# Another order of the joined cross-attention, routing and shared-expert stage, with the next half's score maxima taken behind the residual

**Profiler page.** The page is one execution under the profiler, slowest core; times in us unless marked ns, Lnnn a source line. Parts: engine busy times, 40 slices in busy tenths (PEclk is TensorE's granted clock), DMA queues, the critical chain, the costliest instruction groups (busy, mean ns, idle before and its releaser), DMA issues.

```text
span 986.2 us, 28477 instructions
## 1 busy us (share of the span) xinstructions
PE 835.6 (85%) x10852; PEld 561.1 (57%) x10852; DVE 655.1 (66%) x1552; ACT 445.4 (45%) x755; POOL 328.4 (33%) x338
## 2 busy tenths in 40 slices
PE   2989989999999989998997787878786499999991
PEld 1645445555555555555555565656553389888881
DVE  6657677777777777777753467676757267666661
ACT  0322235555555555555564243535352155555551
POOL 5110001111111111111112232656567247667666
PEclk9999999999999999999999586878797699999996
DMA  5599541212213131312000330414246656676652
GB/s 165 170 189 202 146 131 36 72 46 61 56 42 76 31 75 38 76 33 65 4 4 18 110 105 23 130 56 156 72 162 162 175 111 108 103 119 112 105 87 22
DMA packets 96515, 90.07 MB, mean 91 GB/s; under 512 B 13283, under 2 KB 87984, under 8 KB 96256
## 3 DMA queue, kind: packets, MB, share of 16 engines
q1 hardware_dynamic: 79744, 70.89, 27.3%
q0 software_dynamic: 16640, 17.36, 10.2%
HBM read 46.93 MB, written 38.65 MB: 87 GB/s over the span
## 4 chain that ended last, share of the span: by engine, by line
PE 48%; DVE 21%; DMA 11%; issue 11%; POOL 5%; ACT 2%; POOLq 1%; SPq 1%; ACTq 0%; DVEq 0%
DVE mx L787 11%; PE banks L1414 10%; PE banks L1364 5%; PE banks L1340 5%; PE banks L1599 4%; POOL y L551 3%; PE banks L1329 3%; DMA y<-xn,blk_rows 2%; DMA y<-xn,w_raw 2%; PE banks L1365 2%; PE banks L1550 2%; PE banks L1360 2%; PE banks L1387 2%; PE banks L1442 2%; DMA y<-s_h,w_raw 2%
## 5 line engine op out<-in xcount | busy, mean ns | idle before, releaser
L787 DVE TENSOR_REDUCE mx<-banks 128x1 f32<-128x320 f32 (+2 forms) x576 | 279.5, 523 | 105.4 <-PE banks L1365 65.0
L1166 ACT ACTIVATE probs<-banks 128x640 f32<-128x640 f32 (+1 forms) x288 | 207.9, 775 | 177.9 <-PE banks L1395 157.4
L1414 PE MATMUL banks<-probs,v 128*32 128x128 f32 (+2 forms) x3840 | 128.9, 269 | 0.3
L1662 PE MATMUL banks<-xT,w_hi 128*128 128x256 f16 x640 | 112.5, 274 | 2.2 <-issue 2.0
L1414 PEld LDWEIGHTS banks<-probs,v 128*32 128x32 f32 x3840 | 90.0, 109 | 26.8 <-issue 4.5
L439 POOL TENSOR_TENSOR x_rows<-x_rows,att 128x256 f32<-128x256 f32 x32 | 23.1, 722 | 226.6 <-DVE att L830 226.6
L1364 PE MATMUL banks<-k_stack,q_stack 128*64 128x128 f16 x768 | 86.7, 237 | 11.8 <-DVE mx L787 1.9
L1365 PE MATMUL banks<-k_stack,q_stack 128*64 128x192 f16 (+1 forms) x768 | 86.7, 244 | 1.7 <-issue 1.7
L1662 PE MATMUL banks<-xT,w_lo 128*128 128x256 f16 x320 | 87.7, 274 | 0.0
L432 POOL DMA_DIRECT2D q_stack<-mT x64 | 32.0, 505 | 153.0 <-DVE mT L807 152.8
L1364 PEld LDWEIGHTS banks<-k_stack,q_stack 128*64 128x64 f16 x768 | 41.5, 107 | 70.1 <-DVE mx L787 39.3
(11 more groups left out here) (206 smaller groups left out, 1692.6 us busy)
## 6 DMA issues: line engine op xcount, KB each, us to landing
w_raw<-in_w_all SPq DMA_DIRECT2D x9, 768.0 KB, 6.2
blk_rows<-slots SPq DMA_DIRECT2D x20, 265.0 KB, 3.2
w_raw<-slots SPq DMA_DIRECT2D x20, 265.0 KB, 3.3
k_stack<-qk_parts SPq DMA_DIRECT2D x72, 64.0 KB, 2.2
q_stack<-qk_parts SPq DMA_DIRECT2D x72, 64.0 KB, 2.3
v_rows<-v_out SPq DMA_DIRECT2D x16, 272.0 KB, 4.6
v<-v_rows SPq DMA_DIRECT2D x8, 544.0 KB, 4.5
v<-v_rows SPq DMA_DIRECT2D x16, 272.0 KB, 5.9
```

Source lines behind the costliest of these rows:

```text
L787: nc.vector.tensor_reduce(mx[:, pair, col:col + 1], WORK[r][:, 0:width], AX.X, ALU.max).then_inc(work_used[r], 1)
L1166: nc.scalar.activation(probs[q % 3][:, 2 * p:2 * p + 2, 0:width], ST[p][:, :, 0:width], ACT.Exp, scale=SCALE).then_inc(exped[p], 1)
L1414: last = nc.tensor.matmul(PO[32 * k:32 * k + 32, bank, at:at + tokens.stop - tokens.start], V[hf][:, which, key_tile, h * VW:h * VW + 32], ...
L1662: last = nc.tensor.matmul(ps[:, base + r, GROUP * m:GROUP * m + GROUP], w[:, e, which, c, P * m:P * m + P], (x_lo if lo else x_hi)[r][:, c ...
```

**Starting point.**

| what | before |
| --- | --- |
| median of 3 runs | 982.69 us |
| profiled execution | 987.9 us, span 986.2 us |
| TensorE busy, share of the span | 835.6 us, 85% |
| VectorE busy | 655.1 us, 66% |
| ScalarE busy | 445.4 us, 45% |
| GpSimd busy | 328.4 us, 33% |
| 604 to 655 us (two halves): TensorE, VectorE, GpSimd busy | 41.81, 36.07, 25.86 us |
| the same stretch: granted TensorE clock | 0.80 |
| 604 to 706 us (four halves): VectorE's wait for the ScalarE cast (L923) | 5.9 us |
| 630 us: matmuls of the scores' bias (L1545), then of the scores (L1550) | 0.71, 1.94 us |
| turn of a half (L1525) at 583 and 621 us | 0.87, 1.08 us |
| residual of a half on VectorE (L964 x4) | 1.66 us |
| GpSimd's scatters from 739.87 us to the end of the stage | one each 1.28 us as a rule, 0.3 us idle between |
| last slots written, last scatter issued | 749.4 us, 772.1 us |

**Reference program.**

```python
x = x + attn(layernorm(x), ...)          # 16 heads of 16, block-sparse in blocks of 64
x = x + xattn(layernorm(x), ctx, ...)    # 77 context keys, one head of 256
x = x + ffn(layernorm(x), ...)

# xattn
q = query @ Wq + bq; k = ctx @ Wk + bk; v = ctx @ Wv + bv
out = softmax(q @ k.T) @ v
# ffn
scores = softmax(xt @ gate_w.T)                     # 8 experts
top_vals, top_idx = top_k(scores, 2)
combine = sum(one_hot(top_idx, 8) * top_vals[..., None], axis=1)
for each expert: y += combine_e * ((silu(xt @ W1 + B1) * (xt @ W3 + B3)) @ W2 + B2)
z = (silu(xt @ sw1 + sb1) * (xt @ sw3 + sb3)) @ sw2 + sb2      # the shared expert
return y + z
```

**Change tried.** On TensorE the down projection of the shared expert moves to the next step, behind the scores; the first up projection, the turn of the next half, the second up projection, ranks and router logits now stand ahead of the value matmuls. The ranks move from bank 3 to bank 0, behind the logits, and into the odd steps. On VectorE the maxima of the next half's scores (`maxima`) come directly behind the residual; `shared_y` is one half later, the low part of the weights, the kept logits and the slots are elsewhere in the step, and `route_logits` stays at its end. ScalarE's copies change places with the SiLU; stores of finished tokens move with `shared_y`.

```diff
--- before.py
+++ after.py
@@ -66,7 +66,7 @@
 CAP = BATCH * TOKENS + GROUP
 BLOCKS = -(-(BATCH * TOKENS * TOP_K // GROUP + EXPERTS - 1) // 4) * 4
 LIST_BLOCKS = BATCH * TOKENS // GROUP
-RANKS_AT = 0
+RANKS_AT = 320 + HALF * EXPERTS
 COUNTS_AT = RANKS_AT + TILES * EXPERTS
 ID_COL, GATE_COL = DIM, DIM + 1
 ROW = GATE_COL + EXPERTS
@@ -682,8 +682,8 @@
                 if n < EXPERTS - 1:
                     sp.wait_ge(low_made, n + 1)
                     load_weights(n + 2, n % 2)
-                if n >= LAG + 2 and n % 2 == 0:
-                    store_base((n - LAG) // 2 - 1)
+                if n >= LAG + 3 and n % 2 == 1:
+                    store_base((n - LAG - 3) // 2)
 
             sp.wait_ge(tails_ready, 1)
             for e in range(EXPERTS):
@@ -699,7 +699,7 @@
             sp.wait_ge(low_made, EXPERTS + 1)
             for k in range(BUFS):
                 load_expert(Block(0, k))
-            for b in range((HALVES - LAG) // 2 - 1, BATCH):
+            for b in range((HALVES - LAG - 4) // 2 + 1, BATCH):
                 store_base(b)
             for quad in range(1, BLOCKS // BUFS):
                 for k in range(BUFS):
@@ -935,26 +935,36 @@
                                                           in1=tiles[:, 2 * j:2 * j + 2, :], op0=ALU.mult, op1=ALU.add)
                 last.then_inc(sy_kept, 1)
 
+            def maxima(n):
+                dve.wait_ge(cs_made, n + 1)
+                nc.vector.tensor_reduce(neg_max[:], ps[:, 0, 0:HALF * KEYS].rearrange("p (t k) -> p t k", k=KEYS), AX.X, ALU.max,
+                                        negate=True).then_inc(neg_ready, 1)
+
             def step(b, s, inner=False):
                 n = halves_at(b, s)
                 last = not inner and s == 1
                 m = n - LAG
-                dve.wait_ge(cs_made, n + 1)
-                nc.vector.tensor_reduce(neg_max[:], ps[:, 0, 0:HALF * KEYS].rearrange("p (t k) -> p t k", k=KEYS), AX.X, ALU.max,
-                                        negate=True).then_inc(neg_ready, 1)
-                if n >= 3 and n % 2 == 1:
-                    route_ranks(n // 2 - 1)
+                if n == 0:
+                    maxima(0)
                 if n >= 1:
                     norm3(n - 1, b - (1 - s), 1 - s)
+                if m >= 1:
+                    shared_y(m - 1)
                 if not last:
                     tile_moments(n + 1, stats, stat2, var2, mv2)
+                if n >= 1:
+                    low_part(n - 1, 1 - n % 2)
                 if n == 0:
                     dve.wait_ge(ff_bias_in, 48)
                     nc.vector.tensor_scalar(b3_sb[:], b3_sb[:], W_SCALE, None, ALU.mult)
+                if not last:
+                    norm(n + 1, mv2, rs2, rstd2, xn2, [(turned2, n + 1)], xn2_ready)
                 if m >= 0:
                     shared_h(m)
-                if not last:
-                    norm(n + 1, mv2, rs2, rstd2, xn2, [(turned2, n + 1)], xn2_ready)
+                if n >= 1:
+                    keep_logits(n - 1)
+                if n >= 3 and n % 2 == 1:
+                    route_ranks(n // 2 - 1)
                 dve.wait_ge(cp_ready, n + 1)
                 nc.vector.reciprocal(row_rec[:], row_sum[:]).then_inc(rec_ready, 1)
                 dve.wait_ge(rec_ready, n + 1)
@@ -964,19 +974,16 @@
                     lastx = nc.vector.scalar_tensor_tensor(out=tile_, in0=ps[:, 4 + t // 2, 256 * (t % 2):256 * (t % 2) + 256],
                                                            scalar=row_rec[:, t:t + 1], in1=tile_, op0=ALU.mult, op1=ALU.add)
                 lastx.then_inc(x2_ready, 1)
+                if not last:
+                    maxima(n + 1)
                 if m >= 0:
                     shared_h_low(m)
                 wait_apart(dve, x2_ready, n + 1)
                 tile_moments(n, stats3, stat3, var3, mv3)
                 if n >= 1:
-                    keep_logits(n - 1)
                     shared_x_low(n - 1)
                 if n >= 2 and n % 2 == 0:
                     route_logits(n // 2 - 1)
-                if n < HALVES:
-                    low_part(n, n % 2)
-                if m >= 0:
-                    shared_y(m)
 
             def norm3(n, b, s):
 
@@ -1037,9 +1044,9 @@
 
                 of = slice(TILES * part, TILES * part + TILES)
                 dve.wait_ge(ranked, part + 1)
-                link(nc.vector.tensor_tensor(t8a[:], ps[:, 3, RANKS_AT:RANKS_AT + TILES * EXPERTS].rearrange("p (t e) -> p t e", e=EXPERTS),
+                link(nc.vector.tensor_tensor(t8a[:], ps[:, 0, RANKS_AT:RANKS_AT + TILES * EXPERTS].rearrange("p (t e) -> p t e", e=EXPERTS),
                                              per_tile(next_at[:]), ALU.add))
-                link(nc.vector.tensor_tensor(next_at[:], next_at[:], ps[:, 3, COUNTS_AT:COUNTS_AT + EXPERTS], ALU.add))
+                link(nc.vector.tensor_tensor(next_at[:], next_at[:], ps[:, 0, COUNTS_AT:COUNTS_AT + EXPERTS], ALU.add))
                 for k in range(TOP_K):
                     link(nc.vector.tensor_tensor(t8b[:], t8a[:], oh[k][:], ALU.mult))
                     link(nc.vector.tensor_reduce(slot_f[:, k, of], t8b[:], AX.X, ALU.add))
@@ -1053,11 +1060,13 @@
 
             each_half(dve, step)
             norm3(HALVES - 1, BATCH - 1, 1)
+            shared_y(HALVES - 3)
+            low_part(EXPERTS - 1, 1)
             shared_h(HALVES - 2)
             keep_logits(HALVES - 1)
+            route_logits(BATCH - 1)
             shared_h_low(HALVES - 2)
             shared_x_low(HALVES - 1)
-            route_logits(BATCH - 1)
             route_ranks(BATCH - 1)
             shared_y(HALVES - 2)
 
@@ -1209,10 +1218,10 @@
                 lastp.then_inc(cp_ready, 1)
                 act.wait_ge(cp_turned, n + 1)
                 nc.scalar.copy(cpT[:], ps[:, 3, :]).then_inc(cpT_copied, 1)
+                if not first:
+                    copy_xT(n - 1, 1 - s, turned3, 1, xT3, [(sx_lo_made, n - 1)] if n > 1 else [], xT3_copied)
                 if n - LAG >= 0:
                     shared_sil(n - LAG)
-                if not first:
-                    copy_xT(n - 1, 1 - s, turned3, 1, xT3, [(sx_lo_made, n - 1)] if n > 1 else [], xT3_copied)
                 if not last:
 
                     copy_xT(n + 1, 1 - s, turned2, 1, xT2[1 - s], [], xT2_copied)
@@ -1249,11 +1258,11 @@
                 nc.scalar.activation(gate_probs[:], logits[:], ACT.Exp).then_inc(exp_done, 1)
 
             each_half(act, step)
+            copy_xT(HALVES - 1, 1, turned3, 1, xT3, [(sx_lo_made, HALVES - 1)], xT3_copied)
             shared_sil(HALVES - 2)
-            copy_xT(HALVES - 1, 1, turned3, 1, xT3, [(sx_lo_made, HALVES - 1)], xT3_copied)
             shared_h_high(HALVES - 2)
+            gate_exp(BATCH - 1)
             shared_x_high(HALVES - 1)
-            gate_exp(BATCH - 1)
             split_weights(EXPERTS, 0, EXPERTS // 2 + 1)
             shared_sil(HALVES - 1)
             shared_h_high(HALVES - 1)
@@ -1540,7 +1549,8 @@
                 first, last_ = not inner and s == 0, not inner and s == 1
                 pe.wait_ge(xT2_copied, n + 1)
                 if not first:
-                    pe.wait_ge(lg_kept, n - 1) if not isinstance(n, int) else need(pe, lg_kept, n - 1)
+                    need(pe, lg_kept, n - 1)
+                    need(pe, ids_ready, (n - 2) // 2)
 
                 nc.tensor.matmul(ps[:, 0, 0:HALF * KEYS].rearrange("p (t k) -> p t k", k=KEYS), ones[:],
                                  g0[:, bass.ds(KEYS * b, KEYS)].unsqueeze(1).broadcast_to([1, HALF, KEYS]), start=True, stop=True)
@@ -1550,36 +1560,34 @@
                         last = nc.tensor.matmul(S, xT2[s][:, c, P * t:P * t + P], G[:, c, bass.ds(KEYS * b, KEYS)], start=False,
                                                 stop=(c == CHUNKS - 1), skip_group_check=True)
                 last.then_inc(cs_made, 1)
-                if n - LAG >= 0:
-                    shared_up(n - LAG, 0)
+                if n - LAG >= 1:
+                    shared_down(n - LAG - 1)
                 if first:
                     pe.wait_ge(pads, 2)
                 pe.wait_ge(cp_ready, n + 1)
-                if n >= 3 and n % 2 == 1:
-                    pe.wait_ge(ids_ready, n // 2)
                 for t in range(HALF):
                     last = nc.tensor.transpose(ps[:, 3, P * t:P * t + P], cp[:, t, :], ident[:])
                 last.then_inc(cp_turned, 1)
                 if not first:
-                    pe.wait_ge(xT2_copied, n + 1)
                     turn(n - 1, xn3[1 - s], 1, xn3_ready, xT3_copied, turned3)
                 if n - LAG >= 0:
+                    shared_up(n - LAG, 0)
+                if not first:
+                    pe.wait_ge(xT3_copied, n)
+                if not last_:
+                    turn(n + 1, xn2, 1, xn2_ready, xT2_copied, turned2)
+                if n - LAG >= 0:
                     shared_up(n - LAG, 1)
+                if n >= 3 and n % 2 == 1:
```

(24 more changed lines are left out.)

**After the run.** The kernel now needs 4.5% more time.

The changed kernel takes 1029.12 us (median of 4 runs, 1026.88 to 1029.45) against 984.28 us of the kernel before on the same chip: ratio 1.0449, 95% interval 1.0418 to 1.0481. It is 45 us slower, outside the forecast range of 977 to 1003.

What follows compares the result with a forecast made beforehand. VectorE's waits were taken to decide the joined stage, its work unchanged: 2 to 3 us gained in six halves, given back at the start, plus 5 us for GpSimd's queue and 4 for TensorE's lower level: 990 us, range 977 to 1003.

Steps and rivals of the forecast that it cites:

- The waits for TensorE come out nearly even: Joined stage, VectorE per half: new waits sum to 6.1 us against 6.4 before; 2 to 3 us gained over six halves.
- Logits and values: Joined stage, TensorE: router logits (1.9) and value matmuls (1.8) behind the second up projection, about 1.4 us less VectorE work meanwhile.
- the scores 1.0, where it was 1.2: Joined stage: scores, 2.7 us with their bias at the faster level, cost 1.2 us beyond the residual's 1.7.
- The second up projection behind the turn: Joined stage, TensorE: it stands behind the next half's turn, 0.9 + 2.6 us after the norm.
- VectorE's work per half is the same: Joined stage: VectorE's work, about 18 us per half, is the same before and after, so only its waits count.
- GpSimd's queue delays the inverse deviation: Joined stage: eight dispatches and the bias add push the next inverse deviation about 2.5 us in two halves, +5 us.
- At the start the first two residuals come 2 us later each: Start of the joined stage: the first two residuals come 2 us later each, giving back the 2 to 3 us gained.
- TensorE's lower level costs 4 us on top: Joined stage: TensorE still has idle stretches, so some path matmuls run at the lower level, +4 us.
- The end gains nothing: End of the joined stage: earlier routing gains nothing, as GpSimd's dispatches were already back to back there.
- the case of 976 us for the other side: Joined stage: TensorE stays at the faster level, GpSimd doesn't collide, last routing comes 4 us earlier: 976 us; no separate chance.

**Why the prediction was wrong.**

**The main cause.** The change made the kernel 45 us slower, and about half of that, 21 to 24 us, is GpSimd between VectorE's moments (mean and variance) and its norm. VectorE now makes the moments of a half and, one operation later, wants the inverse deviation that GpSimd makes from them. With the inverse deviations left out (VectorE multiplied by the variance), the changed kernel fell from 1029.1 to 1004.5 us while the kernel before, at 986.3 us in those runs, took 983.3 without them. In the profiled executions of the changed kernel this took 8.6 us off the stretch from the first to the fourth residual (a residual is the addition of the cross attention to one half), 9.1 us off the next four halves (to the eighth residual; "the four halves" from here on) and 5.2 us off the part from the eighth residual to the last scatter. In the four halves VectorE no longer waited 10.9 us for GpSimd and its norms were 5.9 us shorter; 4.6 us came back where the low part of the weights now met GpSimd's bias add, and 2.4 in a wait for TensorE. In the kernel before, one norm had the low parts, the last sum of the shared expert and the wait for the scores in between, the other the shared expert's gating with its wait for TensorE, and these hid GpSimd wholly in the same four halves: the norm waited 0.0 us for it. Over the whole joined stage it waited 1.8 us in the kernel before and 19.7 us after the change.

**The waits for TensorE come out nearly even, 6.1 us per half against 6.4.** The balance was right, one term was too small. Measured in four halves: 30.1 us after against 29.1 before, 7.5 and 7.3 per half, the wait for ScalarE's cast (5.9 us before, none after) counted in. Logits and values cost 1.3 us per half, where 1.4 was forecast, and the scores 1.0, where it was 1.2. The second up projection behind the turn, priced at 3.5 us per half, was waited for 5.2 (20.9 us in four halves); part of that is TensorE's lower level, below.

**VectorE's work per half is the same.** This step failed. The operations are the same, but in four halves 28 norm instructions took 15.5 us instead of 10.0, since one group of four in each odd half (counted from 0) ran beside GpSimd's bias add and took 4.14 us instead of 1.38. In the kernel before, the bias add of 657.25 us ran while VectorE stood waiting for the scores, from 657.58 to 660.28 us.

**GpSimd's queue delays the inverse deviation by 2.5 us in two halves: 5 us in all.** This is the main step that failed, and not by its own term but by what the sum put at nothing beside it. The queue was priced rightly: two norms waited 3.56 us where those without a queue waited 1.25, so it cost 2.3 us each, and with GpSimd's dispatches and bias add moved behind the inverse deviation the wait fell by 4.7 us, from 10.9 to 6.2, and the four halves took 110.7 us instead of 117.8. But the sum priced only the queue. What one VectorE operation leaves uncovered of GpSimd's time from variance to inverse deviation, about 1.2 us in front of five of the seven norms, had no term: 6.2 us in four halves. Nor had the longer norms, 5.5 us. Together with the queue that makes 16.4 us in four halves, against 5 in all.

**At the start the first two residuals come 2 us later each.** Mis-sized, by as much as the GpSimd term: 17.0 us and not 4. The first came 2.2 us later, the second another 10.0, the third another 4.8. The first figure says little, as the first residual started anywhere from 554.0 to 563.2 us in the profiled executions of the changed kernel and its variants. The timeline of the changed kernel before the second residual (start, us, engine, line, operation, idle before):

```profile
572.29 1.38 DVE L900 TENSOR_SCALAR xn<-x_rows,mv,rs 128x256 f32<-128x256 f32 x4 [1.24 <-POOL rs L457]
...
573.77 1.94 PE L1534 MATMUL banks<-ident,xn 128*128 128x128 f32 x8 [4.19 <-issue]
...
575.51 3.42 PE L1541 MATMUL banks<-gate_sb,xT 128*128 128x8 f32 x16
...
578.78 3.76 PE L1589 MATMUL banks<-Vc,cpT 128*128 128x256 f32 x8
578.97 0.19 DVE L995 COPY logits<-banks 128x32 f32<-128x32 f32 x1 [5.29 <-PE banks L1541]
...
582.66 1.66 DVE L974 SCALAR_TENSOR_TENSOR x_rows<-banks,row_rec,x_rows 128x256 f32<-128x256 f32 x4 [3.41 <-PE banks L1589]
```

Turn, logits and values stand one behind the other, after a norm, and all at TensorE's lower level of 1.2 GHz (the turn 1.9 us and the values 3.8, where the higher level of 2.4 GHz gives 1.1 and 2.0), behind 4.2 us in which TensorE was idle; the granted clock from 555 to 580 us was 0.64 (0.70 before). VectorE waits 5.3 + 3.4 us; before, the second residual followed its norm at once.

**TensorE's lower level costs 4 us on top.** About right for the middle halves, with more at the start, as above. The mean hides it (the granted clock of the four middle halves was 0.80 before and 0.81 after), as it is a matter of which matmuls run at the lower level. Pieces of the chain that ended last, and VectorE's wait behind them, in an even half and then in an odd one:

```profile
657.39 1.94 PE banks L1534 x8
659.34 3.54 PE banks L1607 x12
...
662.99 1.41 DVE L917 SCALAR_TENSOR_TENSOR s_h<-banks,b_sb,s_h 128x512 f32<-128x512 f32 x2 [5.70 <-PE banks L1607]
...
690.06 1.07 PE banks L1534 x8
691.13 2.59 PE banks L1607 x12
...
693.84 1.41 DVE L917 SCALAR_TENSOR_TENSOR s_h<-banks,b_sb,s_h 128x512 f32<-128x512 f32 x2 [3.88 <-PE banks L1607]
```

In the even half TensorE had stood idle for 6.0 us behind the norm, and turn and second up projection took 5.5 us instead of 3.7; VectorE waited 1.8 us longer. In the next even half it waited 6.3 us, 2.4 longer: 4.2 us in two halves. It does not come from GpSimd's delay: without the inverse deviations TensorE still stood idle 4.6 us there and the turn took 1.94 us, so this belongs to the part of the loss that stays. In the kernel before it was the scores that ran at the lower level in such halves (3.7 us instead of 2.0, a wait of 2.7 us instead of 1.4).

**The end gains nothing, as GpSimd's dispatches are back to back.** It lost 6.3 us. GpSimd was not back to back after the change; its row before the last 16 dispatches:

```profile
784.56 0.97 POOL L515 DMA_INDIRECT slots<-rows,slot  x1 [0.30 <-issue]
791.09 0.97 POOL L515 DMA_INDIRECT slots<-rows,slot  x1 [5.56 <-DVE slot L1053]
```

It waited 5.6 us for the last slots, where the gap was 0.3 us before. Without inverse deviations this last part took 51.7 us instead of 56.9 (50.6 in the kernel before).

**The rest.** With GpSimd's inverse deviations out of the way in both kernels 21 us are left. Between the profiled executions of these two, 9.5 us lie from the first to the fourth residual, 5.3 in the four halves and 4.2 ahead of the first residual, where executions differ by that much anyway. Putting the maxima of the next half's scores back to the head of the next step took about 9 of the 21 (997.2 us, ratio 1.0104 against 1.0198), and putting second up projection and value matmuls ahead of the turn about 5 (ratio 1.0144, not clear of the noise). The two were not run together, and the kept logits and slots ahead of the residual were not moved back, so how the rest divides stays open. Each move on TensorE alone changed which wait VectorE stood in: with the value matmuls alone put ahead of the turn, the wait for them (3.4 us in four halves) went and 8.4 us came at two other places.

**The sum itself.** The kernel before, 5 us for the queue and 4 for the lower level make 991.7 us, not 990, and the case of 976 us for the other side lies just outside the stated range. Both are small beside the miss.

**What to carry to other kernels.**

When engines pass work back and forth, count for each pair of dependent operations on the busy engine what lies between them, and what the helper in between needs from its input to its output, with its queue; an order that puts the consumer right behind its producer shows the helper's latency, less the little that stands between, even if the helper is busy only a third of the time. Moving one operation out of a wait frees nothing if the next wait stands behind the same chain: sum the waits of the busy engine by what ended them, for every engine, not only for the one that looks like the partner. Operations of GpSimd and VectorE that come to lie side by side have to be priced together.

**What the runs showed of the hardware.**

A bias add on GpSimd that runs beside a VectorE operation can hold it for the add's whole length. Timeline of the changed kernel:

```profile
678.51 4.14 DVE L900 TENSOR_SCALAR xn<-x_rows,mv,rs 128x256 f32<-128x256 f32 x4
...
680.14 2.35 POOL L501 TENSOR_TENSOR x_rows<-x_rows,b_all 128x1024 f32<-128x1024 f32 x1
...
688.58 1.38 DVE L900 TENSOR_SCALAR xn<-x_rows,mv,rs 128x256 f32<-128x256 f32 x4 [1.25 <-POOL rs L457]
```

Four norms take 1.38 us by themselves and 4.14 beside the bias add: 2.8 us more, about the add's 2.35. Without inverse deviations the order shifted, and the low part of the weights met it:

```profile
641.08 4.07 DVE L909 SCALAR_TENSOR_TENSOR w_lo<-w_raw,w_hi 128x1536 f16<-128x1536 f32 x1
641.16 2.36 POOL L501 TENSOR_TENSOR x_rows<-x_rows,b_all 128x1024 f32<-128x1024 f32 x1
```

It took 4.07 us instead of 1.73. The page "SBUF — State Buffer" of the Trainium skill, section "SBUF: two separate sides", says that VectorE and GpSimd share one pair of ports as an exclusive lock for a whole instruction, and that the other blocks; of VectorE's instructions it names those in a two-port mode and, against a GpSimd operation that reads SBUF, those with two inputs there. By that rule, the trace agrees: both VectorE operations grew by the length of the add (2.8 and 2.3 us against 2.35) and not by a share of it. The add can also be the one that is held. In the changed kernel it took 3.08 us beside a low part of the weights that had started 0.84 us ahead of it and kept its 1.73 us:

```profile
650.54 1.73 DVE L909 SCALAR_TENSOR_TENSOR w_lo<-w_raw,w_hi 128x1536 f16<-128x1536 f32 x1
651.38 3.08 POOL L501 TENSOR_TENSOR x_rows<-x_rows,b_all 128x1024 f32<-128x1024 f32 x1
```
